# Layer norm, mixture of experts and local attention in one kernel: another router product, more row buffers and other orders at three seams

## The chip, the cores and the metric

The kernel runs on one core of a Trainium2 chip. The metric is the device time of one execution in microseconds (us). Engines are named as in the profile: PE is TensorE's matmul and PEld its load of weights, DVE is VectorE, ACT is ScalarE, POOL is GpSimd, SP is SyncE, which here only issues DMAs ("SPq" is its queue).

## What is computed

x holds 16 sequences of 256 rows with 256 values, in f32. The reference, cut to its core:

```
xn = layernorm(x)
s  = attention(xn)         # 16 heads of 128, rotary embedding, window of 64, times w_o
logits = xn @ router_w.T   # 16 experts
idx = top_k(logits + router_bias, 2)
w   = softmax(logits) at idx, normalised to sum 1
moe = sum over both of w * ((silu(xn @ Wu[e]) * (xn @ Wg[e])) @ Wd[e])
moe = moe + (silu(xn @ Su) * (xn @ Sg)) @ Sd     # a shared expert of width 256
out = x + s * silu(moe)
```

## The kernel before

The 4096 rows are 8 groups of 512 (NG = 8); a group has four row tiles of 128 (GJ = 4). Each engine has its own program, written out by hand, and engines meet at semaphores only; each engine takes its instructions in order, and so does SP's queue. A wait therefore holds up all that stands behind it on its engine. Products that need accuracy are split into a high and a low part with three matmuls (mm3, L1215, which is the line L1218 of the profile).

**First stage.** SP loads x in eight pieces of 512 KB, with the constants (keep: identity, cosine, sine, mask) and the small weights (shared expert and router) between the fourth and the fifth (L356 to L361). Rows are normalised in four turns of two groups. DVE takes the statistics (stats, L841), aggregates them and runs 13 short steps for 1/sqrt (norm_turn, L850), with the statistics of the next turn between the steps (L873); it normalises the even group (L879) and ACT the odd one (normalise_second, L623). Four row buffers xn are used in turn. PE transposes a normalised group (x_transposed, L1224, 8 transposes), ACT copies it out to one of two buffers xT_raw (x_out, L598), PE forms the router product with the 16 router columns as the stationary operand and 512 moving columns (router, L1232), ACT copies the 16 x 512 logits out (logits_out, L619), and PE transposes them back (logits, L1240) so that tokens are on partitions. SP stores each normalised group (store_xn, L363; expert tiles are gathered from there later) and each transposed one (store_xT, L368).

**Shared stage.** In eight steps PE forms the shared expert's products (up, L1263, and down, L1272, two steps later). The transposed groups 6 and 7 are still in place; the others are loaded back by SP (load_xT, L378), and each is split into a high half by ACT (x_hi, L616) and a low half by DVE (x_lo, L903), which overwrites xT_raw and so waits for its store and its router product. DVE meanwhile works out the routing: top 2, counts, positions and one-hot tables, which PE sums in four quarters (table, L1320), to a table that names the token in each of 80 x 128 expert slots (slot_f, slot_i, L1019 to L1022). SP also loads the experts' weights (load_we, six pieces of 1 MB) and the first attention weights (load_qkv, nine of 512 KB), from L396 on.

**Expert stage.** For each of 80 tiles of 128 slots, POOL gathers the rows with an indirect DMA, eight tiles ahead (gather, L533), PE transposes them (L1351), forms up and gate products (L1368) and the down product (L1379), and SP stores the result. The attention weights are split beside that (L732, L1075).

**Attention.** 256 units (UNITS), each a head of one sequence pair's half, run as a pipeline: projections, rotary embedding (swap_halves on ACT, times_cos on DVE, rope and rope_sum on POOL), scores on PE, masked maximum on DVE (L1099), exponentials and normalising on ACT, and then the turning of the probabilities: DVE transposes blocks of 32 (turn_blocks, L1112) and SP moves the blocks that change partitions, eight DMAs for a pair of units (move_blocks, L451). PE multiplies by v (attend, L1447) and, five units behind the scores, by w_o (project_out, L1404). Only the last pair of units is turned on PE (transposed, L1466, and transposed_out, L771). Before the loop PE forms the first projections and the first four value tiles (first_values, L1422), ahead of which it waits for ACT to copy the tile before out of the one bank.

## Time and profile before

| What | us |
|---|---|
| median of 3 runs (lowest, highest) | 1279.61 (1279.32, 1279.95) |
| the profiled execution | 1280.7 |
| its span, from the first to the last instruction | 1278.6 |
| PE busy in the span | 1235.6 |
| ACT busy | 1029.3 |
| DVE busy | 977.5 |
| POOL busy | 859.8 |
| mean granted PE clock, as a share of full speed | 0.996 |

A profile row of the timeline has the start in us from the span's start, the length in us, the engine, the line of the kernel, the operation, what it writes and reads, how many instructions are merged in it, and in brackets how long the engine stood idle before it and what ended that. "issue" is an idle time for which the profile shows no wait. Matmuls overlap each other and their ends are modelled, so differences of starts say more than lengths.

### The profile page before, as it was taken

The page shows a single profiled execution, that of the slowest core. Times are in us where ns is not written, and L with a number is a line of the kernel's source. Part 1 is how long each engine was busy: PE and PEld are TensorE (multiplying, and loading weights), DVE is VectorE, ACT ScalarE, POOL GpSimd, SP SyncE. Part 2 cuts the span into 40 slices and gives each one's busy share as a digit, 9 for nine tenths or more (in the row PEclk, how much of TensorE's full clock was granted, in tenths as well). Part 3 has the DMA queues.
Part 4 walks back from the last instruction along what each step waited for, and adds up shares of the span by engine and source line. Part 5 has one row for each costly group of instructions (what it writes and reads, how often), then busy time and mean ns, then how long its engine had stood idle before and what let it go on. Part 6 is the DMA issues. An engine that isn't in the chain of part 4 may idle for free. (4 is left out here: it accounts for less than half of the span.)

```text
span 1278.6 us, 26787 instructions
## 1 busy us (share of the span) xinstructions
PE 1235.6 (97%) x7445; PEld 1094.3 (86%) x7445; DVE 977.5 (76%) x3604; ACT 1029.3 (81%) x2863; POOL 859.8 (67%) x722
## 2 busy tenths in 40 slices
PE   4999999989999999999999999999999999999996
PEld 2578899968888888988889888889888898889885
DVE  7795455558888778877887888788878887888785
ACT  4656676689888888888888888888888888888884
POOL 0356666466876786678667866786678668766861
PEclk9999999999999999999999999999999999999999
DMA  8865655632211120112011202110211021101201
GB/s 301 306 209 182 195 168 172 148 105 64 57 23 48 35 60 14 48 40 57 15 49 39 56 15 64 41 38 15 64 49 32 15 64 52 27 14 48 64 15 42
DMA packets 119783, 97.48 MB, mean 76 GB/s; under 512 B 74208, under 2 KB 109152, under 8 KB 118880
## 3 DMA queue, kind: packets, MB, share of 16 engines
q1 hardware_dynamic: 112736, 76.99, 19.7%
q0 software_dynamic: 6912, 18.88, 6.1%
q8 instruction: 62, 1.02, 0.3%
q14 instruction: 73, 0.60, 0.2%
HBM read 55.00 MB, written 27.26 MB: 64 GB/s over the span
## 5 line engine op out<-in xcount | busy, mean ns | idle before, releaser
L561 POOL TENSOR_TENSOR rot<-rot,keep 128x512 f32<-128x512 f32 x256 | 333.4, 1302 | 232.6 <-ACT rot L752 230.3
L1218 PE MATMUL bank<-xb,wqkv_hi 128*128 128x512 f32 x1024 | 343.2, 416 | 0.0
L1104 DVE CUSTOM_DVE_ANT_0 p<-bank,keep 128x128 f32<-128x128 f32 (+1 forms) x512 | 145.6, 322 | 161.8 <-PE bank L1402 161.7
L1218 PE MATMUL bank<-wo_hi,ao 128*128 128x256 f32 x1024 | 256.7, 314 | 2.2 <-DVE ao L1182 2.1
L1126 DVE STREAM_TRANSPOSE pT<-p 32x64 f32<-32x64 f32 x1016 | 237.7, 234 | 19.4 <-ACT p L768 6.2
L761 ACT ACTIVATE p<-p,nmax 128x128 f32<-128x128 f32 (+1 forms) x512 | 213.1, 418 | 5.1 <-DVE nmax L1104 4.4
L751 ACT COPY rot<-bank 64x512 f32<-64x512 f32 x256 | 149.2, 583 | 83.9 <-PE bank L1218 80.0
L1218 PE MATMUL bank<-xb,wqkv_lo 128*128 128x512 f32 x512 | 203.2, 397 | 0.0
L768 ACT ACTIVATE p<-p,rsum 128x128 f32<-128x128 f32 (+1 forms) x512 | 191.5, 421 | 7.1 <-DVE wo_lo L1086 1.2
L1096 DVE TENSOR_TENSOR qcos<-bank,keep 128x512 f32<-128x512 f32 x256 | 175.7, 686 | 10.2 <-ACT rot L752 6.0
L1218 PEld LDWEIGHTS bank<-wo_hi,ao 128*128 128x128 f32 x1024 | 175.8, 189 | 4.6 <-DVE ao L1182 3.4
L566 POOL TENSOR_TENSOR q<-qcos,rot 128x512 f32<-128x512 f32 x128 | 166.0, 1297 | 18.8 <-POOL rot L561 0.5
L566 POOL TENSOR_TENSOR k<-qcos,rot 128x512 f32<-128x512 f32 x128 | 165.0, 1289 | 19.5 <-DVE qcos L1096 1.8
L1218 PEld LDWEIGHTS bank<-xb,wqkv_hi 128*128 128x128 f32 x1024 | 157.8, 191 | 1.0
L1218 PE MATMUL bank<-wv_hi,xb 128*128 128x512 f32 x384 | 151.6, 395 | 0.9 <-ACT v L756 0.9
L752 ACT COPY rot<-bank 64x512 f32<-64x512 f32 x256 | 147.9, 578 | 3.1
L1218 PE MATMUL bank<-wo_lo,ao 128*128 128x256 f32 x512 | 144.0, 281 | 0.0
L806 ACT CAST ao<-bank 128x256 fp32r<-128x256 f32 x256 | 93.1, 364 | 46.9 <-PE bank L1458 46.9
L1457 PE MATMUL bank<-pT,v 128*128 128x192 f32 x512 | 125.7, 326 | 2.4 <-DMA pT<-turned 1.7
L1402 PE MATMUL bank<-k,q 128*128 128x192 f32 x512 | 126.1, 328 | 0.0
L1127 DVE STREAM_TRANSPOSE turned<-p 128x288 f32<-128x288 f32 x254 | 121.6, 479 | 3.4
L1401 PEld LDWEIGHTS bank<-k,q 128*128 128x128 f32 x512 | 95.4, 189 | 31.2 <-POOL k L566 10.6
(169 smaller groups left out, 2481.7 us busy)
## 6 DMA issues: line engine op xcount, KB each, us to landing
slot_rows<-yc SPq DMA_DIRECT2D x80, 128.0 KB, 2.3
pT<-turned SPq DMA_DIRECT2D x635, 16.0 KB
we<-in_we SPq DMA_DIRECT2D x6, 1024.0 KB, 6.6
pT<-turned SPq DMA_DIRECT2D x381, 8.0 KB
qkv_raw<-in_wqkv SPq DMA_DIRECT2D x9, 512.0 KB, 6.0
xg<-in_x SPq DMA_DIRECT2D x8, 512.0 KB, 9.6
xn_rows<-xn SPq DMA_DIRECT2D x8, 512.0 KB, 5.0
xT_groups<-xT_raw SPq DMA_DIRECT2D x8, 512.0 KB, 4.0
```

The source lines that it names most:

```text
L561: nc.gpsimd.tensor_tensor(rot, rot, sin, ALU.mult).then_inc(s["d_sin"], 1)
L566: nc.gpsimd.tensor_tensor(m["qk"][head_par][par][:, :], m["qcos"][:, :], m["rot"][par][:, :], ALU.add).then_inc(s["d_rope"], 1)
L751: nc.scalar.copy(m["rot"][b][0:64, :], bank[b][64:128, :])
L752: nc.scalar.copy(m["rot"][b][64:128, :], bank[b][0:64, :]).then_inc(s["d_qs"], 1)
L761: last = nc.scalar.activation(m["p"][par][:, cols], m["p"][par][:, cols], ACT.Exp, bias=m["nmax"][par][:, k:k + 1], scale=-1.0, accum_out= ...
L768: last = nc.scalar.activation(m["p"][par][:, cols], m["p"][par][:, cols], ACT.Copy, scale=m["rsum"][par][:, k:k + 1])
L1096: tt(m["qcos"][:, :].rearrange("p (b n) -> p b n", b=2), bank[par][:, :].rearrange("p (b n) -> p b n", b=2), cos, ALU.mult).then_inc(s["d_ ...
L1104: last = nc.vector.tensor_tensor_reduce(out=m["p"][par][:, cols], in0=bank[2 + par][:, cols], in1=mask[:, cols], scale=-SCALE, scalar=3e38 ...
L1126: nc.vector.transpose(m["pT"][n % 3][rows, i:i + 7:6, b, :], p[rows, i:i + 7:6, :])
L1218: last = mm(dst, w[a], v[b], start=start and i == 0, stop=stop and i == 2, skip_group_check=shared_bank)
L1402: mm(bank[2 + b][:, 128:320], q[:, at + 128:at + 256], k[:, at + 64:at + 256], start=True, stop=True).then_inc(s["d_s"], 1)
L1457: mm(to[:, 0:192], v[:, 2 * b, col:col + HD], pT[:, 0:6, b, :], start=True, stop=False, skip_group_check=True)
```

## The change

- **Loads.** The first group of x has a semaphore of its own (x_first). The identity and the 32 router columns are loaded as small pieces behind the second group; the other small weights come behind all of x, the rest of keep behind the stores of the first stage.
- **Statistics.** DVE starts with the first group alone. The statistics of turn 1 are no longer between the steps of turn 0 but behind its normalising.
- **Row buffers.** There are eight xn buffers, four of them in memory that the attention weights use later. The normalising waits for no store. Four of the stores of xn (groups 0 to 3) run in the first stage, those of groups 4 to 7 in steps 2 and 3 of the shared stage.
- **Router.** The 128 x 128 block of xT_raw is the stationary operand and the 16 router columns move, so that tokens come out on partitions, straight into the bank of the logits. logits_out and the transposes of the logits are gone, and the routing waits for half of the stores of xn.
- **Weights.** The six pieces of expert weights are loaded two each in steps 3 to 5, six pieces of attention weights in steps 6 and 7, and the last three behind the shared stage and the reload of the first group for attention.
- **First expert tiles.** The last down product writes banks 4 and 5 and doesn't wait for the copy of the one before. The slot table is written as integers by the fused step. POOL waits for the first token table alone before its first four gathers.
- **Start of attention.** The first value tiles alternate between banks 5 and 4; the cosine product of projection 3 comes right behind the first masked maximum.
- **End of attention.** The last two pairs of units (252 to 255) are turned on PE, with an order of their own on PE, ACT and DVE.

```diff
--- before.py
+++ after.py
...
+QKV_EARLY = 6
...
-LAST_PAIR = UNITS // 2 - 1
+LAST_PAIR = UNITS // 2 - 2
+OWN = 2 * LAST_PAIR
...
+def values_bank(tile):
+
+    return 4 if tile < GJ and tile % 2 else 5
...
+            with ExitStack() as early_rows:
+                xn_late = [sb(early_rows, f"xn{i}", [P, GJ, D]) for i in range(4, NG)]
...
-                m["xn"] = [sb(a1, f"xn{i}", [P, GJ, D]) for i in range(4)]
-                sb(a1, "lgT", [E, 2, GT])
+                m["xn"] = [sb(a1, f"xn{i}", [P, GJ, D]) for i in range(4)] + xn_late
...
+        def down_bank(g):
+            return 6 if g < NG - 1 else 4
...
+            def load_x(g, sem):
+                sp.dma_start(m["xg"][:, g * GJ:(g + 1) * GJ, :], group_rows(x, g)).then_inc(sem, 16)
+
+            load_x(0, s["x_first"])
+            load_x(1, x_in[0])
+            sp.dma_start(m["keep"][:, 0:P], consts_keep[:, 0:P]).then_inc(s["ident_in"], 16)
+            sp.dma_start(m["small_raw"][:, RT:SMALL_W], small[:, RT:SMALL_W]).then_inc(s["router_in"], 16)
+            for g in range(2, NG):
+                load_x(g, x_in[g // 2])
+            sp.dma_start(m["small_raw"][:, 0:RT], small[:, 0:RT]).then_inc(s["small_in"], 16)
...
-                sp.dma_start(group_rows(xn_rows, g), m["xn"][k][:, :, :]).then_inc(xn_out[k], 16)
+            def store_xn(g):
+                sp.wait_ge(a_norm[g % 2], g // 2 + 1)
+                sp.dma_start(group_rows(xn_rows, g), m["xn"][g][:, :, :]).then_inc(xn_out[g // 4], 16)
...
+                sp.dma_start(xT_groups[g], m["xT_raw"][par][:, :, :]).then_inc(xT_out[par], 16)
+
+            for g in range(NG):
+                store_xT(g, g % 2)
+                if 2 <= g < 6:
+                    store_xn(g - 2)
+            sp.dma_start(m["keep"][:, P:KEEP_W], consts_keep[:, P:KEEP_W]).then_inc(s["keep_in"], 16)
...
+                if i < 4:
+                    for g in (4, 6) if i == 2 else (5, 7):
...
-                if i < 2 + WE_LOADS - 2:
-                    load_we(i)
+                if i < 6:
+                    for n in ((), (0, 1), (2, 3), (4, 5))[i - 2]:
+                        load_we(n)
...
+                        load_qkv(3 * (i - 6) + n, s["qkv_in"])
...
-                if i < NG - 1:
-                    load_qkv(6 + i - NG + 4)
...
+            for n in range(QKV_EARLY, QKV_LOADS):
+                load_qkv(n, s["qkv_in_late"])
...
-            for k in range(4):
-                pool.wait_ge(xn_out[k], 16 * NG // 4)
+            for k in range(2):
+                pool.wait_ge(xn_out[k], 16 * NG // 2)
...
-            pool.wait_ge(s["c_cur"], 2)
             for r in range(CU):
+                if r % half == 0:
+                    pool.wait_ge(s["c_cur"], r // half + 1)
...
-            def logits_out(g):
-                act.wait_ge(s["a_rt"], g + 1)
-                nc.scalar.copy(m["lgT"][:, g % 2, :], bank[ROUTER_BANKS[g % 2]][0:E, :]).then_inc(s["a_rtev"], 1)
...
-                wait(act, xn_out[g % 4], 16 * (g // 4))
-                wait(act, s["a_xT"], g - 3)
                 for j in range(GJ):
                     c = turn % 2 * PAIR + GJ + j
-                    last = nc.scalar.activation(m["xn"][g % 4][:, j, :], m["xg"][:, g * GJ + j, :], ACT.Identity,
+                    last = nc.scalar.activation(m["xn"][g][:, j, :], m["xg"][:, g * GJ + j, :], ACT.Identity,
...
-            logits_out(NG - 3)
...
-            act.wait_ge(s["qkv_in"], 16 * QKV_LOADS)
-            with act.Fori(1, CT) as n:
+            act.wait_ge(s["qkv_in"], 16 * QKV_EARLY)
+            with act.Fori(1, 1 + QKV_EARLY) as n:
+                slot_turn(n)
+            act.wait_ge(s["qkv_in_late"], 16 * (QKV_LOADS - QKV_EARLY))
+            with act.Fori(1 + QKV_EARLY, CT) as n:
...
-                nc.scalar.copy(m["v"][i // GJ % 2][:, i % GJ, :], bank[5][:, :]).then_inc(s["d_ve"], 1)
+                nc.scalar.copy(m["v"][i // GJ % 2][:, i % GJ, :], bank[values_bank(i)][:, :]).then_inc(s["d_ve"], 1)
...
-            for g in range(UNITS):
+            for g in range(OWN + 1):
...
+            normalise(OWN + 1, 1)
+            attended_behind(OWN - 3)
+            exps(OWN + 2, 0)
+            transposed_out(OWN)
+            attended_behind(OWN - 2)
+            normalise(OWN + 2, 0)
+            exps(OWN + 3, 1)
+            transposed_out(OWN + 1)
+            attended_behind(OWN - 1)
+            normalise(OWN + 3, 1)
+            attended_behind(OWN)
+            transposed_out(OWN + 2)
+            attended_behind(OWN + 1)
+            transposed_out(OWN + 3)
+            attended_behind(OWN + 2)
+            attended_behind(OWN + 3)
...
-                if j == 0:
+                if turn == 0 and j % GJ == 0:
+                    dve.wait_ge((s["x_first"], x_in[0])[j // GJ], 16)
+                elif j == 0:
...
-                    if turn + 1 < TURNS and k < PAIR:
+                    if 0 < turn < TURNS - 1 and k < PAIR:
...
-                wait(dve, xn_out[g % 4], 16 * (g // 4))
-                wait(dve, s["a_xT"], g - 3)
                 for j in range(GJ):
-                    last = ts(m["xn"][g % 4][:, j, :], m["xg"][:, g * GJ + j, :], mean[:, j:j + 1], y[:, j:j + 1], ALU.subtract, ALU.mult)
+                    last = ts(m["xn"][g][:, j, :], m["xg"][:, g * GJ + j, :], mean[:, j:j + 1], y[:, j:j + 1], ALU.subtract, ALU.mult)
...
+                if turn == 0:
+                    for j in range(PAIR):
+                        stats(1, j)
...
-            dve.wait_ge(s["a_lg"], NG)
-            for k in range(4):
-                dve.wait_ge(xn_out[k], 16 * NG // 4)
+            dve.wait_ge(s["a_rt"], NG)
+            dve.wait_ge(xn_out[0], 16 * NG // 2)
...
-            step(stt(m["slot_f"][:, :], bank[0][:, 0:ST], float(P), m["slot_f"][:, :], ALU.mult, ALU.add))
+            stt(m["slot_i"][:, :], bank[0][:, 0:ST], float(P), m["slot_f"][:, :], ALU.mult, ALU.add).then_inc(s["b_tab"], 1)
             nc.vector.memset(m["ended"][:, :], 0.0).then_inc(y_out[YR - 1], 16)
-            nc.vector.tensor_copy(m["slot_i"][:, :], m["slot_f"][:, :]).then_inc(s["b_tab"], 1)
...
-                wait(dve, s["d_turned"], min(g - 1, 2 * LAST_PAIR))
+                if g < OWN + 2:
+                    wait(dve, s["d_turned"], g - 1)
+                else:
+                    dve.wait_ge(s["d_t"], g - OWN - 1)
...
+            times_cos(3, 1)
...
-            for g in range(UNITS):
+            for g in range(OWN + 1):
                 it, u = divmod(g, U)
-                if g < LAG:
+                if 0 < g < LAG:
...
-            for g in range(UNITS - LAG, UNITS):
+            for g in range(OWN - 3, UNITS):
                 attended_lo(g)
                 behind(*divmod(g, U))
+                if g < OWN - 1:
+                    masked_max(g + 5, (g + 5) % 2)
+                    reciprocals(g + 5, (g + 5) % 2)
...
-                for c in range(DC):
-                    last = mm(bank[ROUTER_BANKS[g % 2]][0:E, :], m["small_raw"][:, RT + c * E:RT + (c + 1) * E], m["xT_raw"][g % 2][:, c, :],
-                              start=c == 0, stop=c == DC - 1)
-                last.then_inc(s["a_rt"], 1)
-
-            def logits(g):
-
-                pe.wait_ge(s["a_rtev"], g + 1)
                 for j in range(GJ):
                     at = (g * GJ + j) * E
-                    last = nc.tensor.transpose(bank[3][:, at:at + E], m["lgT"][:, g % 2, j * P:(j + 1) * P], m["ident"][0:E, 0:E])
-                last.then_inc(s["a_lg"], 1)
+                    for c in range(DC):
+                        last = mm(bank[3][:, at:at + E], m["xT_raw"][g % 2][:, c, j * P:(j + 1) * P], m["small_raw"][:, RT + c * E:RT + (c + 1) * E],
+                                  start=c == 0, stop=c == DC - 1, skip_group_check=True)
+                last.then_inc(s["a_rt"], 1)
...
-            pe.wait_ge(s["keep_in"], 16)
-            pe.wait_ge(s["small_in"], 16)
+            pe.wait_ge(s["ident_in"], 16)
+            pe.wait_ge(s["router_in"], 16)
...
-                if g > 0:
-                    logits(g - 1)
-            logits(NG - 1)
...
-                wait(pe, s["a_yev"], g)
+                if g < NG - 1:
+                    wait(pe, s["a_yev"], g)
...
-                        last = mm3(bank[6 + j // 2][:, (j % 2) * D:(j % 2 + 1) * D],
+                        last = mm3(bank[down_bank(g) + j // 2][:, (j % 2) * D:(j % 2 + 1) * D],
...
-                wait(pe, s["d_ve"], j)
+                wait(pe, s["d_ve"], j - 1)
                 for c in range(DC):
-                    last = values(m["xb"][0], 0, j, c, c == 0, c == DC - 1)
+                    last = values(m["xb"][0], 0, j, c, c == 0, c == DC - 1, values_bank(j))
...
+                pe.wait_ge(s["d_cos"], UNITS)
+                wait(pe, s["d_te"], g - OWN - 1)
                 pe.wait_ge(s["d_pn"], g + 1)
                 for k, at in enumerate((0, 64, 192)):
...
-            for g in range(UNITS):
+            for g in range(OWN + 1):
...
-            attend(UNITS - 4)
-            transposed(UNITS - 2)
-            behind_out(UNITS - 5)
-            attend(UNITS - 3)
-            transposed(UNITS - 1)
-            behind_out(UNITS - 4)
-            attend(UNITS - 2)
-            behind_out(UNITS - 3)
-            attend(UNITS - 1)
-            behind_out(UNITS - 2)
-            behind_out(UNITS - 1)
+            behind_out(OWN - 4)
+            attend(OWN - 3)
+            scores(OWN + 2, 1, 0)
+            transposed(OWN + 0)
+            behind_out(OWN - 3)
+            attend(OWN - 2)
+            scores(OWN + 3, 1, 1)
+            transposed(OWN + 1)
+            behind_out(OWN - 2)
+            attend(OWN - 1)
+            attend(OWN + 0)
+            behind_out(OWN - 1)
+            transposed(OWN + 2)
+            attend(OWN + 1)
+            behind_out(OWN + 0)
+            transposed(OWN + 3)
+            attend(OWN + 2)
+            behind_out(OWN + 1)
+            attend(OWN + 3)
+            behind_out(OWN + 2)
+            behind_out(OWN + 3)
...
```

## Rows read from the trace of the kernel before

**Rows 1.** The page, busy time and share of the span, TensorE.

```profile
PE 1235.6 (97%) x7445; PEld 1094.3 (86%) x7445; DVE 977.5 (76%) x3604; ACT 1029.3 (81%) x2863; POOL 859.8 (67%) x722
```

**Rows 2.** Busy time by stretch: length, engines, PE clock, share of DMA, GB/s.

```profile
32.00:45.00 13.00, 12.71 (x62) 5.39 (x60) 6.99 (x12) 10.08 (x18) 0.00 (x0) 1.00 0.94 346
...
126.00:130.00 4.00, 1.06 (x10) 0.82 (x8) 1.09 (x3) 1.35 (x3) 3.09 (x4) 1.00 0.98 342
...
132.00:134.00 2.00, 2.00 (x12) 2.00 (x11) 0.72 (x2) 0.93 (x3) 1.01 (x3) 0.50 0.52 155
```

**Rows 3.** Timeline of DVE in the first stage: start, length, work, idle before.

```profile
6.25 2.71 DVE L846 BATCH_NORM_STATS2 stats<-xg 128x6 f32<-128x256 f32 x8 [6.10 <-DMA xg<-in_x]
...
16.32 0.63 DVE L856 BATCH_NORM_AGGREGATE mv<-stats 128x2 f32<-128x6 f32 x8
...
21.05 0.17 DVE L868 SCALAR_TENSOR_TENSOR shift<-mv,rstd 128x8 f32<-128x8 f32 x1
...
28.74 0.63 DVE L856 BATCH_NORM_AGGREGATE mv<-stats 128x2 f32<-128x6 f32 x8
...
31.83 0.17 DVE L868 SCALAR_TENSOR_TENSOR shift<-mv,rstd 128x8 f32<-128x8 f32 x1
```

**Rows 4.** Timeline of the first stage's end and of expert tiles; store landing (page).

```profile
33.13 2.07 ACT L631 ACTIVATE xn<-xg,shift,rstd 128x256 f32<-128x256 f32 x4
...
36.08 1.09 PE L1229 MATMUL bank<-keep,xn 128*128 128x128 f32 x8
...
36.53 1.47 ACT L639 CAST small_hi<-small_raw 128x1536 fp32r<-128x1536 f32 x1
...
37.11 1.89 PE L1236 MATMUL bank<-xT_raw,small_raw 128*16 128x512 f32 x4
...
38.93 0.42 PE L1245 MATMUL bank<-keep,lgT 16*128 16x16 f32 x4
...
39.28 1.09 PE L1229 MATMUL bank<-keep,xn 128*128 128x128 f32 x8
...
40.30 2.29 DVE L899 TENSOR_TENSOR earlier<-later,same 128x2048 bf16<-128x2048 f32 x1
...
43.93 1.23 DVE L909 TENSOR_TENSOR xT<-xT_raw,xT 128x1024 fp32r<-128x1024 f32 x1 [1.34 <-ACT xT L617]
...
137.13 1.05 PE L1368 MATMUL bank<-xsT,wug 128*128 128x128 f32 x8
...
xT_groups<-xT_raw SPq DMA_DIRECT2D x8, 512.0 KB, 4.0
```

**Rows 5.** DMA, 45 to 128 us, in 40 slices; PE at table 0.

```profile
GB/s 57 292 422 387 379 241 41 401 316 12 0 0 172 385 418 36 140 354 430 87 8 174 367 421 302 0 180 377 415 292 284 229 0 0 0 0 242 263 153 301
...
91.41 1.28 PE L1324 MATMUL bank<-oht,ohp 128*128 128x160 bf16 x16 [0.59 <-ACT oht L671]
```

**Rows 6.** Timeline of POOL and PE at the first gathers; the gathers' landing times.

```profile
119.80 1.28 POOL L514 TENSOR_TENSOR hT<-hs,hT 128x512 fp32r<-128x512 f32 x1 [1.09 <-ACT hT L659]
...
122.35 1.58 POOL L534 DMA_INDIRECT xs<-xn_rows,slot_cur  x1 [0.29 <-POOL slot_cur L531]
...
123.73 0.39 PE L1218 MATMUL bank<-small_hi,hT 128*128 128x256 f32 x1 [1.16 <-ACT ysh L665]
...
130.24 0.44 PE L1356 MATMUL bank<-keep,xs 128*128 128x128 f32 x2 [3.18 <-DMA xs<-xn_rows,slot_cur]
...
DMA to landing us min/median/max: 2.9/3.3/7.8
```

**Rows 7.** Timeline of DVE and PE at the start of attention.

```profile
270.88 0.68 DVE L1096 TENSOR_TENSOR qcos<-bank,keep 128x512 f32<-128x512 f32 x1
...
272.96 0.49 PE L1401 MATMUL bank<-k,q 128*128 128x128 f32 x2 [1.86 <-POOL k L566]
```

**Rows 8.** Timeline of PE at the end of attention.

```profile
1264.56 0.98 PE L1457 MATMUL bank<-pT,v 128*128 128x192 f32 x2 [1.73 <-DMA pT<-turned]
...
1273.98 0.28 PE L1218 MATMUL bank<-wo_hi,ao 128*128 128x256 f32 x1
```

More of the change, by code:

```diff
@@ L306, in build @@
         a_norm = [s["a_norm0"], s["a_norm1"]]
-        xn_out = [s[f"xn_out{i}"] for i in range(4)]
+        xn_out = [s[f"xn_out{i}"] for i in range(2)]
         xT_out = [s["xT_out0"], s["xT_out1"]]
@@ L354, in _ @@
         def _(sp):
-            for g in range(NG):
-                if g == NG // 2:
-                    sp.dma_start(m["keep"][:, :], consts_keep).then_inc(s["keep_in"], 16)
-                    sp.dma_start(m["small_raw"][:, :], small).then_inc(s["small_in"], 16)
-                sp.dma_start(m["xg"][:, g * GJ:(g + 1) * GJ, :], group_rows(x, g)).then_inc(x_in[g // 2], 16)
+            def load_x(g, sem):
[7 more added lines that the diff above has]
+            sp.dma_start(m["small_raw"][:, 0:RT], small[:, 0:RT]).then_inc(s["small_in"], 16)
             sp.dma_start(m["route"][:, :], consts_route).then_inc(s["route_in"], 16)
-            def store_xn(it, k):
-                g = it * 4 + k
-                sp.wait_ge(a_norm[k % 2], it * 2 + k // 2 + 1)
-                sp.dma_start(group_rows(xn_rows, g), m["xn"][k][:, :, :]).then_inc(xn_out[k], 16)
+            def store_xn(g):
+                sp.wait_ge(a_norm[g % 2], g // 2 + 1)
+                sp.dma_start(group_rows(xn_rows, g), m["xn"][g][:, :, :]).then_inc(xn_out[g // 4], 16)
             def store_xT(g, par):
                 sp.wait_ge(s["a_raw"], g + 1)
-                sp.dma_start(xT_groups[bass.ds(g, 1)].squeeze(0), m["xT_raw"][par][:, :, :]).then_inc(xT_out[par], 16)
-            with sp.Fori(0, NG // 4) as it:
-                for k in range(4):
-                    store_xn(it, k)
-                    store_xT(it * 4 + k, k % 2)
+                sp.dma_start(xT_groups[g], m["xT_raw"][par][:, :, :]).then_inc(xT_out[par], 16)
[4 more added lines that the diff above has]
+            sp.dma_start(m["keep"][:, P:KEEP_W], consts_keep[:, P:KEEP_W]).then_inc(s["keep_in"], 16)
             def load_xT(i, par):
@@ L554, in _ @@
             nc.gpsimd.memset(m["pT"][2][:, :, :, :], 0.0).then_inc(s["d_zero"], 1)
+            pool.wait_ge(s["keep_in"], 16)
             def rope(r, par):
@@ L644, in _ @@
             for i in range(2):
-                logits_out(NG - 2 + i)
                 x_hi(i, i)
@@ L664, in rows_out @@
                 for b in range(2):
-                    last = nc.scalar.copy(m["ysh"][par][:, 2 * b:2 * b + 2, :].rearrange("p j d -> p (j d)"), bank[6 + b][:, :])
+                    last = nc.scalar.copy(m["ysh"][par][:, 2 * b:2 * b + 2, :].rearrange("p j d -> p (j d)"), bank[down_bank(i) + b][:, :])
                 last.then_inc(s["a_yev"], 1)
@@ L772, in transposed_out @@
                 n, b = g // 2, g % 2
-                act.wait_ge(s["d_t"], b + 1)
+                act.wait_ge(s["d_t"], g - OWN + 1)
                 to, x = m["pT"][n % 3], bank[b]
@@ L928, in _ @@
             dve.wait_ge(s["b_const"], 5)
-            dve.wait_ge(s["a_lg"], NG)
-            for k in range(4):
-                dve.wait_ge(xn_out[k], 16 * NG // 4)
+            dve.wait_ge(s["a_rt"], NG)
+            dve.wait_ge(xn_out[0], 16 * NG // 2)
             logits = bank[3][:, :].rearrange("p (t e) -> p t e", e=E)
@@ L1203, in _ @@
                     behind(*divmod(g - LAG, U))
-            for g in range(UNITS - LAG, UNITS):
+            for g in range(OWN - 3, UNITS):
                 attended_lo(g)
                 behind(*divmod(g, U))
+                if g < OWN - 1:
+                    masked_max(g + 5, (g + 5) % 2)
+                    reciprocals(g + 5, (g + 5) % 2)
             gated(NG - 1, 1)
@@ L1228, in x_transposed @@
                     for j in range(GJ):
-                        last = nc.tensor.transpose(bank[6 * (k % 2) + c][:, j * P:(j + 1) * P], m["xn"][k][:, j, c * P:(c + 1) * P], m["ident"])
+                        last = nc.tensor.transpose(bank[6 * (g % 2) + c][:, j * P:(j + 1) * P], m["xn"][g][:, j, c * P:(c + 1) * P], m["ident"])
                 last.then_inc(s["a_xT"], 1)
@@ L1388, in project, with values @@
                 return mm3(bank[k][:, :], [w[:, c, col:col + HD] for w in (m["wqk_hi"], m["wqk_lo"])], [xs[:, half * DC + c, :] for half in range(2)], start, stop)
-            def values(xs, quad, j, c, start, stop):
-                return mm3(bank[5][:, :], [xs[:, half * DC + c, j * P:(j + 1) * P] for half in range(2)],
+            def values(xs, quad, j, c, start, stop, to=5):
+                return mm3(bank[to][:, :], [xs[:, half * DC + c, j * P:(j + 1) * P] for half in range(2)],
                            [w[:, c, :] if quad == 0 else v[:, quad - 1, c, :] for w, v in ((m["wv0_hi"], m["wv_hi"]), (m["wv0_lo"], m["wv_lo"]))], start, stop)
@@ L1453, in attend @@
                 else:
-                    pe.wait_ge(s["d_te"], b + 1)
+                    pe.wait_ge(s["d_te"], g - OWN + 1)
                 v, col, pT = m["v"][(u // 8) % 2], (u // 2 % 4) * HD, m["pT"][n % 3]
```

21 lines of the change are left out of this document (7 added, 14 removed).

## The prediction, made before the changed kernel was run

> **What bounds the kernel now.** I read the page first and then the stretches that the edits touch. TensorE (PE) is busy for 97% of the span [rows 1], so most of the span has nothing to win but PE's own work; what an edit can move are the places where PE waits or stands idle. The stretches show them: up to 45 us PE has small work that waits for others, with the DMA engines 0.94 busy in the end, and it works 1.06 us of the 4 us from 126 to 130 [rows 2]. The timeline adds waits at the start of attention, 1.86 us the longest [rows 7], and at its end, 1.73 us the longest [rows 8]. None of the edits touches the steady loops, so a microsecond won at one of these places should arrive at the end.
>
> **First stage.** VectorE (DVE) begins at 6.25 us, when both first groups of x have landed, and takes 2.71 us for eight statistics [rows 3]. With a semaphore of its own for the first group, four of them run in the wait. It lands somewhere from 3.5 to 6.2 us; I take 4.7, the statistics then end at 7.6 instead of 8.96, and 0 is the other end. Turn 0's chain to the shift, now without statistics between its steps, costs what turn 3's costs: from 28.74 to 32.00, 3.26 us [rows 3]. Its shift is ready at 10.9. But the eight statistics of turn 1 now come behind it: 10.9 + 1.4 of normalising + 2.7 is 15.0, and turn 1 from aggregate to shift keeps its 4.9 us (16.32 to 21.22) [rows 3], which ends at 20.0. So all later turns are only 1.3 us early, and the last normalised groups are there at 32.1 and 32.8.
>
> PE has a period of 3.2 us for a group now: transposes 1.03, router 1.82, logit transposes 0.35 (differences of starts) [rows 4]. The logit transposes and ScalarE's (ACT) eight copies of logits go. The new router has 4 row blocks x 2 halves x 2 passes, 16 instructions with a load of 128x128 f32 weights and 16 columns each. No row shows that form. The logit transposes, four in 0.35, give 0.087 each, 1.4 us in all; the expert's 128x128 products, eight in 1.05, give 0.131, 2.1 us [rows 4]. I take the middle, 1.75, a group of 2.8 us: PE is no longer the bound here. The eight row buffers end every wait of the normalising for stores, of which no row shows one; I cost that at 0.
>
> What ends last is then the stores. Subtracting the low half of group 0 on DVE (43.93 to 45.16) [rows 4] releases PE's first shared product, and in the changed kernel it will wait for the store of transposed group 6. ACT has copied group 6 out at about 36.4 (shift at 30.7, normalising 2.1, a copy 1.0, the weights' cast 1.5 until 35.4, a copy 1.0) [rows 4]. By then xT 3, xn 1, xT 4, xn 2, xT 5, xn 3 and xT 6 have been issued from 29.4 on, 3.67 MB; at the 346 GB/s of 32 to 45 us [rows 2] that is 10.6 us, until 40.0. A 512 KB store lands after 4.0 us [rows 4], 1.5 of which are its bytes at that rate; of the other 2.5 I put 1.4 behind the last byte, an estimate. The subtraction then starts at 41.4, **2.5 us earlier**. Bounds: 1.0 where the stores take 1.6 us more; 3.9 where they don't bind and DVE's own constants do, which end 4.6 us after that cast (38.0 to 42.59) [rows 4], at 40.0.
>
> **Shared stage.** Stores of xn 4 to 7 and six expert-weight loads (1 MB each) now sit in steps 2 to 5, behind SP's reloads of xT. Between the reloads of steps 3 to 6 SP has 3.67, 3.15 and 3.15 MB in 30 us, so it needs 332 GB/s. The GB/s slices of 45 to 128 us reach 430 and fall to 0 several times [rows 5], so I count a small lateness: a late reload holds up ACT, and table 0 on PE waited 0.59 us for ACT already [rows 5]. **0.3 us lost**, between 0 and 3.
>
> **First expert tiles.** The last down product writes other banks and no longer waits for ACT's copy: 1.16 us [rows 6]. The cast of the slot table goes, but POOL is busy with its own product until 121.08 [rows 6] and couldn't start sooner; with a wait for the first table alone the gathers start about 0.3 earlier. PE then stood 3.18 us waiting for the second gather, which came when the DMA engines were 0.98 busy [rows 2, 6]. Two of the three weight loads that filled them (512 KB each) are moved behind the shared stage, with the third. With the median 3.3 us to landing [rows 6] the second gather, issued 1.9 us after the first at 122.0, lands at 127.2, the transpose starts at 127.3 instead of 130.24: **3.0 us**. These 3.0 include the down product's 1.16, as the stall behind it is what remains. With 0 the gathers are as late as now; 4.5 adds the half clock of 132 to 134 [rows 2], whose 2 us and as much again around them cost some 1.5.
>
> **Start of attention.** Value tiles alternate between two banks and PE's wait for the copy goes, but PE next waits for POOL's k until 272.96 [rows 7]. The cosine product of projection 3 moves from 270.88 to about 267.8, ahead of DVE's weights, so k and the scores come 1.7 us sooner. The chain behind (cosine, masked maximum, exponentials, swap, in turn) only sees the 0.6 us of the cosine (0.68 with its overlap) taken out of its way, and it is this chain that releases the scores after the next. **0.5 us**; 0 and 1.8 are the ends.
>
> **End of attention.** Units 252 and 253 are turned on PE instead of by DVE and eight block moves, whose landing PE waits 1.73 us for [rows 8]. Two more sets of three transposes cost PE 0.4 each (three at the 0.13 of a transpose in rows 4). The scores of unit 254 now come behind an output product and an attend, at 1256.8, its masked maximum behind DVE's low half at 1258.2, and the path from there runs on ACT: exponentials of 254 until 1259.9, three copies of unit 252 until 1260.6, the high half of unit 250 until 1261.0, then on DVE its low half, a gate and the maximum of 255 until 1262.7, exponentials of 255 until 1263.7, copies of 253, the high half of 251 and the normalising of 255 until 1265.5. PE turns 255 at 1268.0, behind two output products, and with copies, attends and two more output products the last one ends at about 1272.4 instead of 1274.26 [rows 8]: **1.9 us**, by the lengths that the same lines have now. Ends: 0.3 where each pair's copies fall on the path, 3.0 where only PE's work counts.
>
> **Sum.** 2.5 - 0.3 + 3.0 + 0.5 + 1.9 = 7.6. The profiled execution took 1280.7 us (span 1278.6 and 2.1 around it), the median of the runs is 1.1 lower, 1279.61. So 1273.1 for such an execution, **1272.0** as a median.
>
> **Rivals.** (1) The late loads meet the gathers. xb and three weight loads, 2.1 MB, now start where gathers 5 to 9 are in flight; the slowest gather took 7.8 us [rows 6]. Gather 5, issued at 128.9, would land at 136.7, and PE wants it at 133.5: the 3.0 are lost again, 1275.0. For it: the same loads did this before. Against: POOL is some five tiles ahead by then. 0.15.
> (2) Half clock in the first stage. After router 0 PE now has nothing for about 3.5 us, until the second turn; behind the idle 3.2 us before 130.24 the granted clock was 0.50 from 132 to 134, 1.2 instead of 2.4 GHz [rows 2, 6]. Four busy microseconds at half clock cost 2, which leaves 1274.0. Against: between turns PE has slack now. The Trainium skill (TensorE: Matmul & The Clock Gate, section HAM oscillation — how this bites in real kernels) says that idle between bursts of matmuls puts the clock back to half; this trace agrees at 132 to 134. 0.08.
> (3) Slower: the queue of SP. If it moves 3.67, 3.15 and 3.15 MB at 220 GB/s, they take 45 us instead of 30, reloads come up to 15 us late, PE loses 14.5 of them, and the sum is 1286. It decides below 240 GB/s, where 41.5 us are needed and the 11 lost eat the 8 won and 2.6 more. For it: some slices stay between 140 and 300 GB/s; against: others reach 430 [rows 5]. 0.06.
> (4) No change: stage one at its lower end (1.0), gathers as late as before, attention's start nothing, the end 0.3: 1278.3. 0.08.
>
> **How the numbers follow.** The forecast has 0.63. All terms at their low ends give -1.7, at their high ends 13.2; as they are separate, I take 4.5 to either side: 1267.5 to 1276.5, which holds (1) and (2) as well and leaves out (3), (4) and the corners. A measurement of this kernel can tell about 0.2%, 2.6 us, from no change. Faster by more: the forecast, (1) and (2), 0.86; same 0.08; slower 0.06.
>
> **What would show it.** The first fp32r product of the shared stage at about 42.7 us; DVE's subtraction waiting for a store, not for ACT; a router of 16 instructions in about 1.75; the second expert transpose some 5.5 us earlier than 130.24; no wait of PE for block moves at the end, and 4.3 us from the last output product to the end, as now. I am wrong if the first expert transposes are not at least 3 us earlier, or if PE waits for reloaded xT in steps 3 to 6.

## The result and the profile after

The changed kernel takes **1287.81 us** (median of 4 runs, 1287.23 to 1288.53), the kernel before, beside it, 1279.46 (4 runs, 1279.02 to 1279.95). The ratio is 1.0066 with a 95% interval of 1.0054 to 1.0078: 8.4 us or 0.66% slower, where 7.6 us faster was forecast. The profiled execution took 1288.3 us (span 1286.3).

The engines' work as the page counts it, against [rows 1]:

```profile
PE 1245.3 (97%) x7515; PEld 1118.7 (87%) x7515; DVE 974.2 (76%) x3593; ACT 1026.3 (80%) x2861; POOL 858.6 (67%) x722
```

TensorE (PE) is busy 9.7 us longer, with 70 instructions more. The windows show where that is (TensorE's rows: stretch, length, busy time, granted clock, DMA share, GB/s), against [rows 2]:

```profile
16.00:20.00 4.00, 1.91 (x17) 0.97 0.64 256
20.00:60.00 40.00, 38.79 (x172) 0.50 0.43 156
60.00:64.00 4.00, 4.00 (x17) 0.91 0.02 4
32.00:45.00 13.00, 13.00 (x64) 0.50 0.53 193
126.00:130.00 4.00, 4.00 (x36) 1.00 0.02 4
132.00:134.00 2.00, 2.00 (x19) 1.00 0.63 213
```

For 40 us the clock is 0.50, 1.2 instead of 2.4 GHz, in the second row, and TensorE has work for all but 1.2 us of them. Where the DMA engines were 0.94 busy before, 32 to 45 us, they are 0.53 busy now: the stores come later, behind TensorE's transposes. In the stretches of the old expert seam (126 to 134) TensorE is still in the shared stage. Its timeline in the first stage (start, length, work, idle time before and its releaser):

```profile
12.36 3.65 PE L1265 MATMUL bank<-keep,xn 128*128 128x128 f32 x16 [12.36 <-DVE xn L907]
15.80 2.11 PE L1274 MATMUL bank<-small_raw,xT_raw 128*128 128x16 f32 x16
21.21 1.97 PE L1265 MATMUL bank<-keep,xn 128*128 128x128 f32 x8 [3.29 <-DVE xn L907]
22.97 3.48 PE L1274 MATMUL bank<-small_raw,xT_raw 128*128 128x16 f32 x16
...
46.34 1.95 PE L1265 MATMUL bank<-keep,xn 128*128 128x128 f32 x8
48.08 6.85 PE L1274 MATMUL bank<-small_raw,xT_raw 128*128 128x16 f32 x32
54.76 1.20 PE L1255 MATMUL bank<-xT,small_hi 128*128 128x512 f32 x2
```

Router 0 takes 2.11 us, router 1 and all behind it 3.4 (each router is 16 instructions; the last row holds two). A group takes 5.0 us instead of the 3.2 of [rows 4], and the first shared product starts at 54.76. DVE is as early as forecast; its subtraction waits 6.26 us for the router, not for a store:

```profile
4.62 2.88 DVE L876 BATCH_NORM_STATS2 stats<-xg 128x6 f32<-128x256 f32 x8 [4.47 <-DMA xg<-in_x]
...
30.34 0.17 DVE L898 SCALAR_TENSOR_TENSOR shift<-mv,rstd 128x8 f32<-128x8 f32 x1
...
51.60 1.23 DVE L940 TENSOR_TENSOR xT<-xT_raw,xT 128x1024 fp32r<-128x1024 f32 x1 [6.26 <-PE bank L1274]
```

The later seams, TensorE again (answers to [rows 6, 7, 8]):

```profile
138.78 0.44 PE L1384 MATMUL bank<-keep,xs 128*128 128x128 f32 x2 [1.61 <-DMA xs<-xn_rows,slot_cur]
149.10 0.41 PE L1384 MATMUL bank<-keep,xs 128*128 128x128 f32 x2 [1.50 <-DMA xs<-xn_rows,slot_cur]
266.56 0.81 PE L1255 MATMUL bank<-xb,wqkv_hi 128*128 128x512 f32 x2
281.69 0.49 PE L1429 MATMUL bank<-k,q 128*128 128x128 f32 x2 [0.44 <-POOL k L587]
1261.48 0.40 PE L1255 MATMUL bank<-xb,wqkv_lo 128*128 128x512 f32 x1
1266.03 0.39 PE L1255 MATMUL bank<-wo_hi,ao 128*128 128x256 f32 x1 [2.27 <-DVE ao L1216]
1281.64 0.28 PE L1255 MATMUL bank<-wo_hi,ao 128*128 128x256 f32 x1
```

and the three rows of the kernel before that they are compared with and that stand in no group:

```profile
45.37 0.73 PE L1218 MATMUL bank<-xT,small_hi 128*128 128x512 f32 x2
255.44 0.82 PE L1218 MATMUL bank<-xb,wqkv_hi 128*128 128x512 f32 x2
1250.82 0.40 PE L1218 MATMUL bank<-xb,wqkv_lo 128*128 128x512 f32 x1
```

The same places in three of the kernels below, in us of each trace:

| place on TensorE | before | changed | e1, old router | e11, 128 columns | e12, e11 with more |
|---|---|---|---|---|---|
| first shared product | 45.37 | 54.76 | 44.74 | 41.81 | 41.89 |
| second expert transpose | 130.24 | 138.78 | 126.67 | 124.90 | 123.50 |
| first projection product | 255.44 | 266.56 | 253.67 | 251.03 | 249.59 |
| last projection product | 1250.82 | 1261.48 | 1248.55 | 1245.80 | 1244.42 |
| last output product | 1273.98 | 1281.64 | 1269.98 | 1267.21 | 1265.79 |
| span | 1278.6 | 1286.3 | 1274.7 | 1271.9 | 1270.5 |

From the second column less the first: 9.4 us are lost by the first shared product, 0.9 won to the second expert transpose, 2.6 lost over the expert tiles, 0.5 won in attention and 3.0 at its end; the sum is the 7.7 of the spans. Had the clock been full in step 0 of the shared stage, the second line would have won 2.1 more: from line one to line two e1 takes 81.93, the changed kernel 84.02.

### The profile page after: what moved, and what is told of

The parts are those of the page before. It is cut to its first block and busy times, and to the rows that moved or that the text cites. A ratio compares the mean times of both kernels' runs of the same rounds, so it can differ in the third digit from the quotient of the medians.

```text
span 1286.3 us, 26854 instructions
## 1 busy us (share of the span) xinstructions
PE 1245.3 (97%) x7515; PEld 1118.7 (87%) x7515; DVE 974.2 (76%) x3593; ACT 1026.3 (80%) x2861; POOL 858.6 (67%) x722
```

## The experiments

Theory A says that the swapped router's 16-column products keep TensorE at half clock; theory B blames the 3.3 us of idle time before the second turn.

**e1: the old router in the changed kernel.**

```diff
-                        last = mm(bank[3][:, at:at + E], m["xT_raw"][g % 2][:, c, j * P:(j + 1) * P], m["small_raw"][:, RT + c * E:RT + (c + 1) * E],
+                    last = mm(bank[ROUTER_BANKS[g % 2]][0:E, :], m["small_raw"][:, RT + c * E:RT + (c + 1) * E], m["xT_raw"][g % 2][:, c, :],
...
+            logits(NG - 1)
```

> The changed kernel with the router of the kernel before (four products of 512 columns, a copy and four logit transposes a group), all else as changed. Theory A (the 16-column products keep TensorE at half clock): after the same idle time before the second turn the granted clock is down for a few us at most, a group takes about 3.2 us again, the first product of the shared stage starts at 42 to 46 us instead of 54.76, and the time is 1273 to 1277 us, below both kernels. Theory B (the 3.3 us of idle time that the reordered statistics open is the cause, whatever runs behind it): the clock stays at 0.50 past 40 us, the first shared product starts after 48, the time is 1281 or more. Theory C (the stores in SP's order hold the shared stage, not the clock): clock 1.00 behind 25 us, but the subtraction of the low half waits for a store and the first shared product starts at 46 to 52, the time is 1277 to 1283.

Measured: 1274.88 us (9 runs), ratio 0.9965 (0.9954 to 0.9975). The windows of e1:

```profile
20.00:24.00 4.00, 2.85 (x10) 0.63 0.12 47
24.00:28.00 4.00, 4.00 (x19) 0.95 0.93 349
28.00:60.00 32.00, 30.58 (x141) 1.00 0.61 206
```

A shorter idle time at the same place (2.54 us) lowers the clock, and within 5 us it is back. Theory A holds; the idle time by itself costs some 1.5 us (from the transposes of group 2 to those of group 3 it is 4.7 us instead of 3.2).

**e2: the swapped router alone in the kernel before** (the reverse diff, on the kernel before).

> The kernel before with the swapped router alone. Theory A: the granted clock falls to 0.50 in the first stage and stays there to about 60 us, a group takes 5 us, the first shared product starts at 53 to 58 us instead of 45.37, the time is 1288 to 1293 us. Theory B: with the old order of the statistics there is no idle time of over 1 us, the clock stays at 1.00, a group takes about 3.1 us at most, the first shared product starts at 43 to 45.5, the time is 1277 to 1280.

Measured: 1289.16 us, ratio 1.0069 (1.0052 to 1.0087). TensorE's timeline of e2, and its window of 20 to 60 us:

```profile
15.58 3.65 PE L1220 MATMUL bank<-keep,xn 128*128 128x128 f32 x16 [15.58 <-DVE xn L870]
19.02 3.43 PE L1229 MATMUL bank<-small_raw,xT_raw 128*128 128x16 f32 x16
22.29 1.95 PE L1220 MATMUL bank<-keep,xn 128*128 128x128 f32 x8
24.03 3.43 PE L1229 MATMUL bank<-small_raw,xT_raw 128*128 128x16 f32 x16
...
55.78 1.20 PE L1209 MATMUL bank<-xT,small_hi 128*128 128x512 f32 x2
```

```profile
20.00:60.00 40.00, 40.00 (x182) 1.00 0.67 247
```

One part of the change makes all of the loss, with no idle time behind its first instruction. TensorE starts at half clock here (16 transposes in 3.65 us, as in the kernel before) and doesn't leave it in this stage. The column of the clock says 1.00 here, and the lengths say otherwise: 1.95 and 3.43 are those that the changed kernel has at 0.50. The first window of this trace below 1.00 is at 1266 us, so the column can't be taken for a measurement ahead of that.

**e3: the idle time filled.**

```diff
                 router(g)
+                if g == 0:
+                    for _ in range(24):
+                        nc.tensor.transpose(bank[2][:, 0:P], m["ident"], m["ident"])
```

> The changed kernel with 24 transposes of the identity into an unused bank behind router 0, which fill the idle time before the second turn (about 3.1 us at 0.13 each). Theory A: the clock is 1.00 until about 24 us and 0.50 from then to about 60 all the same, the first shared product starts at 52 to 55, the time is 1285 to 1289. Theory B: the clock stays at 1.00 through the first stage, a group takes 3.1 us, the first shared product starts at 42 to 45, the time is 1273 to 1277.

Measured: runs from 1274.3 to 1285.4 us, median 1283.59 (10 runs), ratio 1.0016 (0.9997 to 1.0036). Neither theory had that. From the timeline of e3:

```profile
24.02 1.86 PE L1274 MATMUL bank<-small_raw,xT_raw 128*128 128x16 f32 x16
...
34.52 2.55 PE L1274 MATMUL bank<-small_raw,xT_raw 128*128 128x16 f32 x16
36.91 1.95 PE L1265 MATMUL bank<-keep,xn 128*128 128x128 f32 x8
```

The 24 transposes of 128 columns raised the clock, the routers ran at 1.86 us, and in the middle of router 5 the clock fell, with no idle time since the first transposes. So theory A holds, but not as "at once". The mean granted clock of the ten runs goes with their time, from 0.993 in the fastest to 0.986 in the slowest; only one of them has a trace, so a moment of the fall that differs from run to run is argued and not shown.

**e4: one wide product a group.**

```diff
+                if g > 1:
+                    mm(bank[2][:, :], m["ident"], m["xT_raw"][g % 2][:, 0, :], start=True, stop=True)
```

> The changed kernel with one further fp32 product of 512 columns (into an unused bank, its result is not read) ahead of each of routers 2 to 7. Theory A: the wide product brings the clock back to 1.00 in the first stage, by 40 us at the latest; a group at full clock takes 1.0 + 2.1 + 0.45 = 3.6 us, the first shared product starts at 45 to 51, the time is 1277 to 1284, below the changed kernel although it does more. Theory B and a cost of the products alone: the clock stays at 0.50, six products at 0.9 us make it 5 us longer, the first shared product starts at about 59 to 60, the time is 1292 to 1294.

Measured: 1277.9, 1282.0, 1298.2 and 1299.4 us, too far apart for a verdict. In the trace of the first the clock is 0.50 to 28 us and 1.00 from 32 us on, and the first shared product starts at 47.80, as theory A has it. Why two runs took 20 us more stays open, and with it whether the wide products brought the clock back in them.

**e5: e1 with the late weight loads early.**

```diff
+                    if i == NG - 1:
+                        for n in range(QKV_EARLY, QKV_LOADS):
+                            load_qkv(n, s["qkv_in_late"])
...
-            for n in range(QKV_EARLY, QKV_LOADS):
-                load_qkv(n, s["qkv_in_late"])
```

> The changed kernel with the old router (1274.88 us), and with the last three 512 KB weight loads of attention issued with the three before them in step 7 of the shared stage, where the DMA engines then stand idle from 108 us on, instead of behind the shared stage. Theory (rival 1 of the prediction holds: these loads meet the gathers): TensorE's waits for gathers at 132 and 138 us (0.83 and 1.47 us) go, the wait of 1.6 for the second gather stays, and the time falls by about 2.3 us to 1272 to 1273.5. Rival (the gathers are slow by themselves or through the slot stores): the waits stay, 1274 to 1276. Second rival: the three loads hold up the shared stores behind them, TensorE waits in the last steps of the shared stage, 1275 to 1278.

Measured: 1274.80 us, ratio 0.9965 (0.9951 to 0.9980), the same as e1. TensorE's waits in e1:

```profile
132.12 0.41 PE L1404 MATMUL bank<-keep,xs 128*128 128x128 f32 x2 [0.83 <-DMA xs<-xn_rows,slot_cur]
...
137.98 0.41 PE L1404 MATMUL bank<-keep,xs 128*128 128x128 f32 x2 [1.47 <-DMA xs<-xn_rows,slot_cur]
```

and its window of 130 to 140 us, first in e1, then in e5:

```profile
130.00:140.00 10.00, 7.54 (x56) 1.00 0.89 304
```

```profile
130.00:140.00 10.00, 9.06 (x72) 1.00 0.68 210
```

Both waits are gone, so the loads did meet the gathers. The time shows nothing of it: in the one trace of e5 half clock at 21 to 27 us and waits of 1.1 us in all for two gathers at 240 to 244 us took it back, and that this is so in all its runs is not shown.

**e6: e1 with wide products in the idle time.**

```diff
+            warm(3)
             x_transposed(0)
...
+                if g == 0:
+                    warm(4)
```

> The changed kernel with the old router and seven products of 512 columns whose result is not read: three from 7 us on, ahead of the first transposes, four in the idle time behind router 0. Theory (clock): the first transposes and the second turn run at full clock, 0.13 us a transpose instead of 0.22, the 1.5 us that the half clock costs from 21 to 24.5 go, the first shared product starts at 43 to 43.5 instead of 44.74, the time is 1273 to 1274. Rival: the clock does not rise in time, the seven products run at half clock and push the first transposes or the second turn back by up to 4 us, 1275 to 1279.

Measured: 1275.63 us, ratio 0.9965 (0.9951 to 0.9978). The clock is full and the first shared product starts at 44.03, but the 0.7 us can't be told from e1.

**e7: the end of attention alone** (`LAST_PAIR` and the written-out orders of that end, in the kernel before).

> The kernel before with the other order at the end of attention alone (units 252 and 253 turned on TensorE). Theory: from the last projection product (1250.82 us before) to the end of the span 27.8 us become 24.8 to 26.1, no wait for block moves is left, the time is 1276.9 to 1278.3. Rival (the shorter end of the changed kernel is a piece of chance, of the clock above all, which fell to half at this place in the trace of before): 1279 to 1280.5. The prediction's own term says 1278.0.

Measured: 1278.26 us beside 1278.51 of the kernel before, ratio 0.9991 (0.9982 to 1.0000): by the ratio 1.1 us won, between 0 and 2.3. From the last projection product to the last output product the new order takes 20.2 us in six traces (the changed kernel, e4, e5, e7, e8, e9) at a full clock, and 21.1 to 21.4 in seven others (e1, e3, e6, e10 to e13) in which the clock dips there; the old order, in e2 and before, takes 21.7 and 23.2, both with a dip.

**e8: wide products around the swapped router** (the edit of e6 in the changed kernel).

> The changed kernel, swapped router and all, with seven products of 512 columns whose result is not read (three ahead of the first transposes, four behind router 0). Theory (the swapped router costs nothing as long as the clock is granted in full, and 16-column products keep a full clock for a while, but not for good): 1.00 from 12 to 30 us at least, a group takes 2.6 us. If it holds to the shared stage, the first shared product starts at 42 to 43 us, as the prediction had it, and the time is 1272 to 1274; if it falls after 13 us as in the run with the filled idle time, 45 to 48 us and 1275 to 1279; runs may differ from one another by several us. Rival (16-column products lose the clock at once): 0.50 from about 24 us, first shared product after 50, 1284 or more.

Measured: 1285.60 us (7 runs, 1282.6 to 1288.3), ratio 1.0048 (1.0033 to 1.0063). The windows of e8:

```profile
12.00:24.00 12.00, 9.49 (x57) 1.00 0.59 212
24.00:28.00 4.00, 4.00 (x26) 0.63 1.00 373
28.00:56.00 28.00, 28.00 (x128) 0.50 0.46 167
```

My theory wanted full clock to 30 us at least; it fell at 25, behind one swapped router and idle times of 1.2 and 0.5 us, and stayed down through 28 us of work without a pause. The idle times don't make the fall: e6 has the same two (1.16 and 0.55 us) ahead of its old router, and the transposes behind that take 1.09 us, as at full clock, where e8's take 1.78. TensorE in e6:

```profile
23.01 1.89 PE L1283 MATMUL bank<-xT_raw,small_raw 128*16 128x512 f32 x4 [0.55 <-ACT xT_raw L628]
...
25.18 1.09 PE L1276 MATMUL bank<-keep,xn 128*128 128x128 f32 x8
```

**e9: the edits of e5 and e6 together.**

> The changed kernel with the old router, the seven products that keep TensorE busy ahead of the second turn, and the three weight loads issued in step 7 of the shared stage: the two edits of the runs before together. Theory: clock 1.00 through the first stage, first shared product at 44.0 us, no wait for a gather at 132 to 140 us; against the old router alone (1274.88 us) 0.7 and 1 to 2 less, 1272.0 to 1273.5, some 0.45 to 0.55% below the kernel before of the same chip. Rival (what the early loads win is lost to later gathers or to POOL's k at the start of attention): 1274 to 1275.5, no better than the old router alone.

Measured: 1274.79 us beside 1279.59, ratio 0.9960 (0.9944 to 0.9975). The trace is as the theory wanted (first shared product at 43.93, no gather late at 132 to 140), the time no better than e1 within its interval.

**e10: old and swapped router in turn** (`if g % 2:` ahead of the swapped form, on e9).

> The same with the routers of groups 1, 3, 5 and 7 swapped (16 products of 16 columns) and those of groups 0, 2, 4 and 6 as before (four products of 512 columns). Theory (it is the 16-column products that lose the clock, and 512-column products between them keep it): clock 1.00 from 12 us to the shared stage; a pair of groups takes 2.6 + 3.2 = 5.8 us instead of 6.4, the last group has no copy of logits to wait for, the first shared product starts at 42 to 43.5 us, the time is 0.5 to 1.5 us below that of the run beside it, 1271 to 1273. Rival (any swapped router loses the clock for good, as it did 13 us or less after the clock rose in three runs): 0.50 from about 30 us on, first shared product at 47 to 50, 1277 to 1281.

Measured: 1277.45 us, ratio 0.9974 (0.9962 to 0.9986). The windows of e10:

```profile
24.00:28.00 4.00, 4.00 (x22) 0.50 0.95 361
28.00:32.00 4.00, 4.00 (x13) 0.69 0.43 156
32.00:44.00 12.00, 12.00 (x84) 1.00 0.77 285
48.00:52.00 4.00, 4.00 (x13) 0.63 0.00 0
```

The first swapped router (group 1) lowers the clock and the products of 512 columns bring it back. Those of groups 3 and 5 leave it at 1.00; behind that of group 7 and 0.88 us of idle time it falls again, in the shared stage. The first shared product starts at 46.29: a middle that gives the rival half.

**e11: the router's columns eight times over**, still the swapped form, with x as the weights:

```diff
-                        last = mm(bank[3][:, at:at + E], ..., m["small_raw"][:, RT + c * E:RT + (c + 1) * E],
+                        n = min(8, NT - g * GJ - j)
+                        last = mm(bank[3][:, at:at + n * E].rearrange("p (n e) -> p n e", e=E), ...,
+                                  m["small_raw"][:, RT + c * E:RT + (c + 1) * E].unsqueeze(1).to_broadcast([P, n, E]),
```

> The changed kernel with the 16 router columns taken eight times over in each product of the swapped router, 128 columns instead of 16 (the copies land in the places of later row blocks, which write them anew; the last group takes fewer). Theory A, sharpened (it is the small number of columns a product, not the exchange of x as weights, that loses the clock): behind the idle time the clock is back at 1.00 by 28 us and stays there, a group takes 3.0 to 3.2 us at full clock although each product does more, the first shared product starts at 43 to 46 us, the time is 1273 to 1276, some 12 us below the changed kernel. Rival (the form loses the clock: a new 128x128 f32 weight block for every product): 0.50 to 60 us, a group takes 6 us, the first shared product starts after 58, 1290 or more.

Measured: **1273.74 us**, ratio 0.9958 (0.9945 to 0.9971), some 14 us below the changed kernel by this one edit. TensorE and DVE in e11:

```profile
21.36 1.35 PE L1265 MATMUL bank<-keep,xn 128*128 128x128 f32 x8 [3.69 <-DVE xn L907]
...
26.92 1.95 PE L1275 MATMUL bank<-small_raw,xT_raw 128*128 128x128 f32 x16
28.70 1.04 PE L1265 MATMUL bank<-keep,xn 128*128 128x128 f32 x8
...
41.81 0.70 PE L1255 MATMUL bank<-xT,small_hi 128*128 128x512 f32 x2 [0.61 <-DVE xT L940]
```

```profile
40.44 1.23 DVE L940 TENSOR_TENSOR xT<-xT_raw,xT 128x1024 fp32r<-128x1024 f32 x1 [0.70 <-DMA xT_groups<-xT_raw]
```

A router takes 1.95 us with 128 columns, 1.86 with 16 (e3) at full clock: 0.09 us is paid for the seven copies, and the clock comes back behind 3.69 us of idle time. So it is not the form, x as the weights, but the number of columns. The subtraction now waits for a store, at 40.44. The clock is not full throughout: it dips once more in the first shared products (0.63 and 0.52 in the windows of 42 to 46 us), and from line one to line two of the table e11 takes 83.1 us where e12, without that dip, takes 81.6.

**e12: e11 with the edits of e5 and e6.**

> The same with the seven products of 512 columns ahead of the second turn and the three weight loads issued in step 7 of the shared stage. Theory A: clock 1.00 from 12 us on, first shared product at 42 to 43.5 us, the time 1271.5 to 1274, at or a little below the same kernel with the old router (1274.79). Rival: dips to 0.50 as with the alternating routers, first shared product at 46 or later, 1276 to 1280.

Measured: **1272.69 us** beside 1279.08 of the kernel before, ratio 0.9947 (0.9932 to 0.9962): 0.53% faster, the fastest kernel of the study, though its interval overlaps that of e11.

**e13: 64 columns** (`min(4, ...)` in e11).

> The changed kernel with the 16 router columns four times over, 64 columns a product. Theory A in steps: between 16 columns (half clock to 60 us) and 128; a group takes 2.6 to 2.8 us at full clock. If 64 are enough: 1.00 by 30 us, first shared product at 42 to 45, 1272 to 1276. If not: 0.50 for most of the stage, first shared product at 50 to 56, 1282 to 1289, runs apart from one another. Rival (the form): as with 16 columns, 54 to 56, 1287.

Measured: 1275.94 us, ratio 0.9976 (0.9965 to 0.9988). The windows of e13:

```profile
20.00:32.00 12.00, 10.78 (x52) 0.50 0.50 186
32.00:36.00 4.00, 4.00 (x30) 0.78 0.51 182
36.00:44.00 8.00, 8.00 (x76) 1.00 0.86 322
```

Between the two: the clock comes back, but 8 us later than in e11 (worked out from the windows, at 33.8 instead of 25.4 us); the first shared product starts at 45.08.

## Why the prediction was wrong, by its steps

**First stage (2.5).** The step that failed is the cost of half clock: the sum has nothing for it, and rival 2, at a chance of 0.08, has "four busy microseconds at half clock cost 2". The idle time that the prediction saw came (3.29 us) and the clock fell; but the prediction took the return for granted, from 132 to 134 us, where 128-column products follow [rows 2]. Here 16-column products follow, and the half clock lasted 40 us. Rival 2 also had the cause only in part: the idle time let the clock fall, but what kept it down are the 16 columns, as e2 has the loss without that idle time. The new router was priced at 1.75 us from rows at full clock alone; at half clock it takes 3.4. The half clock cost 12.1 us against e1 (10.0 to the first shared product and 2.1 in step 0) where the rival had 2. The term of the sum was right for full clock: 16 instructions taken at 1.75 us take 1.70 to 1.78 from start to start (e3, e11). With the clock there, e11 did what the text said, the subtraction behind a store at 40.44 (forecast 41.4), and won 3.6 us to the first shared product where 2.5 stood, with 3.9 as the upper bound. One reading was wrong: the prediction has TensorE up to 45 us at small work that waits for others, but its own row has 12.71 of 13 us busy [rows 2]. So an earlier start alone wins little: with the old router and everything else changed, the first shared product comes 0.6 us earlier (e1), at full clock 1.3 (e6).

**Shared stage (0.3 lost).** TensorE waits 2.3 us for the low halves of xT in the changed kernel, 2.5 before, and 2.5 in e1, where the stage starts on time: rival 3 did not come.

**First expert tiles (3.0).** From the first shared product to the second expert transpose e1 takes 81.93 us instead of 84.87, 2.9 won. But rival 1 came as well, which stood beside the forecast and not in its sum: gathers wait for the late loads, and from that transpose to the first projection product e1 takes 127.0 us instead of 125.2. Some 1.1 of the 3.0 are left. e5 showed the loads to be the cause of the two waits at 132 and 138 us, but with them early that stretch still takes 126.3 us (e5) and 125.9 (e9), so they alone don't explain the loss, and the rest stays open. The prediction's own sign of being wrong came: the changed kernel has the second expert transpose 8.5 us later instead of 5.5 earlier. That e11 has it 5.3 us earlier is luck, 3.6 by the first shared product and 1.8 behind it, where 2.5 and 3.0 stood.

**Start of attention (0.5).** From the first to the last projection product it is 994.9 us in the changed kernel and 995.4 before, but 994.8 and 995.5 in e2 and e7, which keep the old start. A gain of 0.5 can't be seen in that. The waits change place: TensorE's wait for k of 1.86 us [rows 7] is 0.44 in the changed kernel, but behind it stand 1.94 us for DVE's cosine and 3.05 for a later k, where the kernel before has 1.09 for k and 0.67 and 0.94 for ACT's copies.

**End of attention (1.9).** No wait for block moves is left. e7 measured 1.1, between 0 and 2.3; the traces differ by more, through a dip of the clock that comes in 7 of the 13 traces of the new order and in both of the old.

With 128 columns a product 5.3 us (e11) of the forecast 7.6 are won, and 6.4 with the edits of e5 and e6 as well (e12).

## What to carry to other kernels

A swap of operands that leaves few columns to each product can cost the clock of all the work around it: price such a stretch at half clock up to the next wide products, not for the length of the idle time ahead of it, and compare its lengths at both levels of the clock. Where rows show the same length for few and for many columns, try the same product with its columns repeated. And a rival that doesn't exclude the forecast belongs in its sum.

## What the runs showed of the hardware

- With 16 columns a product the clock fell from full to half under work without a pause (e3), and stayed there without one for 28 us (e8) and through 40 us with 1.2 us idle (the changed kernel). With 128 columns it came back, with 64 too, but later (e11, e13). 16 products with 16, 64 and 128 columns take 1.86, 1.90 and 1.95 us at full clock. The Trainium skill (TensorE: Matmul & The Clock Gate, section HAM oscillation — how this bites in real kernels) lays a half clock to idle time between bursts; that agrees with the fall in the idle time before 21.21 us of the changed kernel (0.97 to 0.50), and not with the fall in e3, so the measurement decides there.
- Ten runs of e3 spread over 11 us, where the kernel before spread over 5 (19 runs), and the mean granted clock goes with the time. What sets the moment at which the clock falls stays open.
- The column of the granted clock reads 1.00 ahead of the first change in a trace also where the lengths are those of half clock: in e2 to 60 us, and in the first transposes of the changed kernel (16 in 3.65 us). The spacing of like products tells.
